# A decoder layer on one core: turned input halves in two buffers, the next input turned behind the first pair of scores

## The chip, the cores and the metric

The kernel runs on one core of a Trainium2 chip. The metric is the device time of one execution in microseconds; lower is better. The engines are TensorE (PE), VectorE (DVE), ScalarE (ACT), GpSimd (POOL) and SyncE (SP), which here only issues the transfers.

## The reference

Sixteen sequences of 256 tokens with 128 features go through one decoder layer with normalisation behind each sublayer:

```
x = layernorm(x + attention(x))           # 16 heads of 64, its own layernorm, 2 null keys per head,
                                          # l2-normed q and k, distance bias, causal mask
x = layernorm(x + cross_attention(x, ctx))  # 16 heads of 8, 64 context tokens
x = layernorm(x + h2)                     # h2 = (x W1 + b1) W2 + b2, no function between
```

What matters here is the first line's beginning: `xn` is the normalised input, and q, k, the scores of the null keys and the values are all products of `xn` with constant weights. The output projection is merged into the value weights ahead of the loop, so a head's values have 128 columns instead of 64.

## The kernel before, in words

The program runs over the 16 sequences (i = 0 to 15) in a Python loop that is unrolled in full. Each engine has its own instruction list, written out by hand in the function `iteration`; an engine works strictly in that order, and semaphores between the engines carry the dependences. Iteration i holds the self-attention of sequence i, and between its steps the projections of sequence i+1, the cross-attention and feed-forward of sequence i-1, and the first layernorm (LN1) of sequence i+2.

PSUM has eight banks: S0 to S2 for scores, T0 and T1 for turned probabilities, J0 and J1 for projections and small turns, and one for the attention's output. On PE, `take(bank, sem, value)` waits until the last content of a bank has been read, and notes which semaphore says that the new content has been read.

The steps around the change, for input n = i+1:

- DVE finishes LN1 (`ln1_end`, line 944) one iteration ahead, so that `xn` lies in SBUF.
- PE, `xn_turn(n)` (lines 497 to 502): two 128x128 transposes of `xn` into J0.
- DVE, `split_xnT(n)` (lines 947 to 953): two passes over the turned input in J0 make `xnT_hi` and `xnT_lo`, each 128x256 in the rounded type that PE multiplies fast; a product is then three matmuls, hi by hi, hi by lo and lo by hi (`split_product`, lines 439 to 443).
- PE, `project_qk(n, 0..7)` (line 504): eight chunks of 512 columns, in J0 and J1 by turns, three matmuls each; `project_nulls(n)` (518); `project_v(n, 0..7)` (528).

Chunks 6 and 7 of `project_v(i)` stand at the start of iteration i, and read the halves of input i. There is one buffer for each half, so `split_xnT(i+1)` must not begin before they are done, and it doesn't, because `xn_turn(i+1)` stands behind them on PE.

The order at the start of iteration i (lines 731 to 746 for PE, 1137 to 1151 for DVE, 1402 to 1413 for ACT):

- PE: scores(i, 0, 0), project_v(i, 6), scores(i, 0, 1), project_v(i, 7), xn_turn(i+1), project_qk(i+1, 0), scores(i, 1, 0), project_qk(i+1, 1) and (i+1, 2), scores(i, 1, 1), project_qk(i+1, 3), turn_probs(i, 0), turn_probs(i, 1), scores(i, 1, 2), turn_nulls(i, 0).
- DVE: mask_scores of query tile 0, chunks 0 and 1 (eight heads, line 1004), split_xnT(i+1), mask_scores of chunks 2 and 3, copy_qk(i+1, 0), null_shift(i, 0), then tile 1: chunk 0, copy_qk(i+1, 1), chunk 1, denominators(i, 0) (line 1015), chunk 2 and so on.
- ACT: copy_v(i, 6) (line 1304), the exponentials of tile 0, chunk 0 (four heads, line 1319), copy_v(i, 7), the exponentials of chunks 1, 2 and 3 (twelve heads), null_exponentials(i, 0) (line 1324), exponentials of tile 1, chunks 0 and 1, copy_qk(i+1, 2), chunks 2 and 3, copy_pnT(i, 0) (line 1329).
- POOL: norm_probs(i, 0) (line 1513): waits for all sixteen exponentials of tile 0 and for denominators(i, 0), then divides the probabilities in four chunks (line 1519). PE's turn_probs(i, c) (line 578) waits for its chunk.

Scores in a bank can be overwritten once DVE has masked what was there; denominators(i, 0) on DVE waits for null_exponentials(i, 0) of ACT.

Of the kernel before, what the change touches and what calls it, by code (L numbers as in the profile page):

```python
# [32 lines left out]
F32 = mybir.dt.float32  # L33
F32R = mybir.dt.float32r
ALU = mybir.AluOpType
# [3 lines left out]
P = 128  # L39
NB, SEQ = 16, 256  # L40
# [5 lines left out]
NN = H * NULLS  # L46
# [67 lines left out]
def program(nc, x, ctxT, gamma, w_q, w_kv, wqT, wvT, wout, nk, nvT, q_scale, k_scale,  # L114
            xwq, xwk, xwv, xbq, xbk, xbv, xwoT, xbo, w1b, w2T, b2, ident_in, dist_in, nullbias_in,
            hmask_in, hmask2_in, out):
    with ExitStack() as ctx:
        def sb(name, shape, dt=F32):
            return ctx.enter_context(nc.sbuf_tensor(name, shape, dt))
# [7 lines left out]
        psJ = [ctx.enter_context(nc.psum_tensor(f"psJ{k}", [P, 512], F32)) for k in range(2)]  # L127
# [4 lines left out]
        ident = sb("ident", [P, P])  # L132
# [4 lines left out]
        gam = sb("gam", [P, 1])  # L137
# [22 lines left out]

        xin = sb("xin", [P, NT, P])
        xn = sb("xn", [P, NT, P])
        xnT_hi = sb("xnT_hi", [P, SEQ], F32R)
        xnT_lo = sb("xnT_lo", [P, SEQ], F32R)
        qk = [sb(f"qk{t}", [P, 2 * HD]) for t in range(NT)]
        sq = sb("sq", [P, 2 * HD])
        ssq = sb("ssq", [P, NT, 2 * H])
# [261 lines left out]
        def _(pe):  # L429
# [3 lines left out]
            def take(bank, read_by, value):  # L433

                if bank in read:
                    need(pe, *read[bank])
                read[bank] = (read_by, value)

            def split_product(dst, hi, lo, whi, wlo):

                pe.matmul(dst, hi, whi, start=True, stop=False)  # L441
                pe.matmul(dst, hi, wlo, start=False, stop=False)  # L442
                return pe.matmul(dst, lo, whi, start=False, stop=True)  # L443
# [52 lines left out]

            def xn_turn(n):
                pe.wait_ge(xn_ready, n + 1)
                take('J0', xnT_split, n + 1)
                for t in range(NT):  # L500
                    mm = pe.transpose(psJ[0][:, P * t:P * (t + 1)], xn[:, t, :], ident[:])
                mm.then_inc(xnT_ready, 1)

            def project_qk(n, c):
                if c == 0:
                    pe.wait_ge(xnT_split, n + 1)
                if isinstance(n, int) and n == 0 and c < 4:
                    pe.wait_ge(wsplit_ready, c + 1)
                t, j = c // 4, c % 4
                if c in QK_ACT:  # L510
                    take(f'J{c % 2}', qk_copied_act, chunks_to(QK_ACT, n, c))
                else:
                    take(f'J{c % 2}', qk_copied_dve, chunks_to(QK_DVE, n, c))
                tok, col = slice(P * t, P * (t + 1)), slice(512 * j, 512 * (j + 1))
                split_product(psJ[c % 2][:], xnT_hi[:, tok], xnT_lo[:, tok],
                              wqk_hi[:, col], wqk_lo[:, col]).then_inc(qk_ready, 1)

            def project_nulls(n):
                if isinstance(n, int) and n == 0:
                    pe.wait_ge(wn_split, 1)  # L520
                take('J0', nullraw_copied, n + 1)
                for t in range(NT):
                    tok = slice(P * t, P * (t + 1))
                    mm = split_product(psJ[0][:, NN * t:NN * (t + 1)], xnT_hi[:, tok], xnT_lo[:, tok],
                                       wn_hi[:], wn_lo[:])
                mm.then_inc(nullraw_ready, 1)

            def project_v(n, c):
                t, j = c // 4, c % 4
                if isinstance(n, int) and n == 0 and c < 4:  # L530
                    pe.wait_ge(m_split, 2 * (c // 2) + 2)
                if c in V_ACT:
                    take(f'J{c % 2}', v_copied_act, chunks_to(V_ACT, n, c))
                else:
                    take(f'J{c % 2}', v_copied_dve, chunks_to(V_DVE, n, c))
                tok, col = slice(P * t, P * (t + 1)), slice(512 * j, 512 * (j + 1))
                split_product(psJ[c % 2][:], xnT_hi[:, tok], xnT_lo[:, tok],
                              m_hi[:, col], m_lo[:, col]).then_inc(v_ready, 1)

            def turn_qk(n, c):  # L540
# [181 lines left out]
            def iteration(i, w, g):  # L722


                d, a, c, e = stages(i)

                read['J0'] = (x2T_copied, i - 1) if e else (v_copied_act, chunks_to(V_ACT, i, 4))
                read['J1'] = (v_copied_act, chunks_to(V_ACT, i, 5))
                read['S0'], read['S1'] = (qT_copied, 2 * NT * (i + 1)), (kT_copied, 2 * NT * (i + 1))
                read['S2'] = (h2_added, i - 1)  # L730
                scores(i, 0, 0)
                project_v(i, 6)
                scores(i, 0, 1)
                project_v(i, 7)
                if a:
                    xn_turn(i + 1)
                    project_qk(i + 1, 0)
                scores(i, 1, 0)
                if a:
                    project_qk(i + 1, 1)  # L740
                    project_qk(i + 1, 2)
                scores(i, 1, 1)
                if a:
                    project_qk(i + 1, 3)
                turn_probs(i, 0)
                turn_probs(i, 1)
                scores(i, 1, 2)
                turn_nulls(i, 0)
                weigh_values(i, 0)
                turn_probs(i, 2)  # L750
                weigh_values(i, 1)
                scores(i, 1, 3)
                turn_probs(i, 3)
                weigh_values(i, 2)
                weigh_values(i, 3)
                weigh_nulls(i, 0)
                if c:
                    cross_scores(i - 1, 0)
                if a:
                    project_qk(i + 1, 4)  # L760
                    project_qk(i + 1, 5)
                    project_qk(i + 1, 6)
                if c:
                    cross_scores(i - 1, 1)
                if a:
                    project_qk(i + 1, 7)
                if not c:
                    context_kv()
                turn_probs(i, 4)
                turn_probs(i, 5)  # L770
                for k in range(4, PC):
                    weigh_values(i, k)
                    if k + 2 < PC:
                        turn_probs(i, k + 2)
                    if a and k == 5:
                        project_nulls(i + 1)
                    if w and k == 6:
                        merge_ffn(g)
                    if w and k == 8:
                        turn_ffn(g)  # L780
                    if k == 9:
                        turn_nulls(i, 1)
                weigh_nulls(i, 1)
                if c:
                    pe.wait_ge(y_added, NT * i + 1)
                    turn_cross_probs(i - 1, 0)
                    turn_cross_probs(i - 1, 1)
                for k in range(4):
                    if a and k < 3:
                        project_v(i + 1, k)  # L790
                    if k == 2:
                        cross_q(i)
                    if c and k == 0:
                        weigh_cross_values(i - 1, 0)
                        turn_cross_probs(i - 1, 2)
                        turn_cross_probs(i - 1, 3)
                    if c and k == 1:
                        weigh_cross_values(i - 1, 1)
                    if k == 1:
                        x1_turn(i)  # L800
                    if c and k == 3:
                        merge_cross_heads(i - 1)
                for k in range(4):
                    if a:
                        turn_qk(i + 1, 2 * k)
                        turn_qk(i + 1, 2 * k + 1)
                    if a and k < 3:
                        project_v(i + 1, 3 + k)
                    if a and c and k == 2:
                        x2_turn(i - 1)  # L810
                    if a and c and k == 3:
                        feed_forward(i - 1, g)
# [20 lines left out]
        def _(dve):  # L833
            steps = Steps(dve_step)
# [111 lines left out]

            def split_xnT(n):
                dve.wait_ge(xnT_ready, n + 1)
                steps.mark(dve.tensor_scalar(xnT_hi[:], psJ[0][:, 0:SEQ], gam[:], None, ALU.mult))
                steps.wait(dve)  # L950
                dve.scalar_tensor_tensor(out=xnT_lo[:], in0=psJ[0][:, 0:SEQ], scalar=gam[:],  # L951
                                         in1=xnT_hi[:].bitcast(F32), op0=ALU.mult,
                                         op1=ALU.subtract).then_inc(xnT_split, 1)

            def sum_squares(n, t, half):
# [701 lines left out]
```

## Time and profile before

| | |
|---|---|
| median of 3 runs | 1009.04 us (1008.38 to 1009.17) |
| the profiled execution, its own time | 1014.34 us |
| its span, from the first to the last instruction | 1012.20 us |
| mean granted TensorE clock, as a share of full speed | 0.969 |
| PE busy | 849.9 us (84%) |
| DVE busy | 802.7 us (79%) |
| ACT busy | 660.7 us (65%) |
| POOL busy | 425.7 us (42%) |
| transfers, mean | 15 GB/s |

How to read it: an engine's busy time is the sum of its instructions; what it lacks to the span are waits. A row of the timeline gives the start in us from the span's start, the duration, the engine, the line, and in brackets how long the engine had been idle before it and whose end released it. Matmuls overlap, so that their durations exceed the distance between their starts. Iterations take 58.4 and 59.2 us by turns; every second one also merges the weights of the feed-forward part. Transfers play no part in the stretch looked at: the next input has been loaded and normalised an iteration ahead.

### The profile page before, as it was taken

The page shows a single profiled execution, that of the slowest core. Times are in us where ns is not written, and L with a number is a line of the kernel's source. Part 1 is how long each engine was busy: PE and PEld are TensorE (multiplying, and loading weights), DVE is VectorE, ACT ScalarE, POOL GpSimd, SP SyncE. Part 2 cuts the span into 40 slices and gives each one's busy share as a digit, 9 for nine tenths or more (in the row PEclk, how much of TensorE's full clock was granted, in tenths as well). Part 3 has the DMA queues.
Part 4 walks back from the last instruction along what each step waited for, and adds up shares of the span by engine and source line. Part 5 has one row for each costly group of instructions (what it writes and reads, how often), then busy time and mean ns, then how long its engine had stood idle before and what let it go on. Part 6 is the DMA issues. An engine that isn't in the chain of part 4 may idle for free.

```text
span 1012.2 us, 18717 instructions
## 1 busy us (share of the span) xinstructions
PE 849.9 (84%) x6181; PEld 663.4 (66%) x6181; DVE 802.7 (79%) x2564; ACT 660.7 (65%) x1938; POOL 425.7 (42%) x356
## 2 busy tenths in 40 slices
PE   6898888888888898888889889888888888888774
PEld 5667666765766676576767657666765766676552
DVE  6665779788888978898897888788787988888545
ACT  4475767757685766767676675767667576766532
POOL 0244162543616253361635346173534617253431
PEclk9799999999999999999999999999999999999795
DMA  6000000000100000000100001000100001000000
GB/s 189 6 1 6 6 27 7 6 12 6 28 12 6 6 13 26 6 6 12 27 6 7 11 6 28 11 6 7 27 11 7 6 12 27 1 6 6 6 1 10
DMA packets 26414, 15.56 MB, mean 15 GB/s; under 512 B 4304, under 2 KB 25552, under 8 KB 26320
## 3 DMA queue, kind: packets, MB, share of 16 engines
q1 hardware_dynamic: 26320, 14.38, 5.0%
q8 instruction: 50, 0.82, 0.3%
q14 instruction: 44, 0.36, 0.1%
HBM read 12.27 MB, written 2.10 MB: 14 GB/s over the span
## 4 chain that ended last, share of the span: by engine, by line
PE 45%; DVE 25%; ACT 18%; issue 6%; POOL 4%; DMA 2%; DVEq 0%; ACTq 0%; POOLq 0%
PE psY L600 12%; ACT pr L1319 9%; PE psS L566 6%; PE psT L586 5%; PE psS L636 4%; ACT sq L1291 3%; POOL pr L1519 3%; PE psJ L441 3%; PE psS L548 3%; PE psJ L443 2%; PE psJ L442 2%; DVE xp L1061 2%; DVE xmax L1059 2%; DVE ssq L957 2%; ACT xpT L1367 2%
## 5 line engine op out<-in xcount | busy, mean ns | idle before, releaser
L1519 POOL TENSOR_TENSOR pr<-pr,rden 128x512 f32<-128x512 f32 x192 | 192.9, 1040 | 379.2 <-ACT pr L1319 195.8
L600 PE MATMUL psY<-val,pT 128*128 128x128 f32 x1536 | 206.5, 281 | 31.3 <-ACT pT L1334 23.7
L1319 ACT ACTIVATE pr<-pr,nmin 128x256 f32<-128x256 f32 (+1 forms) x512 | 225.3, 443 | 10.8 <-DVE nmin L1004 10.2
L600 PEld LDWEIGHTS psY<-val,pT 128*128 128x128 f32 x1536 | 186.6, 193 | 41.8 <-issue 22.2
L1004 DVE CUSTOM_DVE_ANT_0 pr<-psS,alibi,nullmin 128x256 f32<-128x256 f32 (+1 forms) x512 | 183.7, 414 | 26.4 <-PE psS L566 24.4
L1510 POOL TENSOR_TENSOR qk<-qk,rn 128x1024 f32<-128x1024 f32 x64 | 121.1, 1913 | 88.8 <-DVE x L870 50.2
L586 PE MATMUL psT<-ident,pr 128*128 128x128 f32 x768 | 116.9, 279 | 20.2 <-POOL pr L1519 20.2
L566 PE MATMUL psS<-kT,qT 64*128 64x256 f32 (+1 forms) x1024 | 111.7, 346 | 19.3 <-DVE nmin L1004 12.9
L586 PEld LDWEIGHTS psT<-ident,pr 128*128 128x128 f32 x768 | 88.9, 143 | 39.9 <-POOL pr L1519 32.7
L566 PEld LDWEIGHTS psS<-kT,qT 64*128 64x128 f32 x1024 | 78.2, 189 | 48.5 <-DVE nmin L1004 19.4
L1319 ACT ACTIVATION_READ_ACCUMULATOR pr<-pr,nmin 128x1 f32 x512 | 96.6, 189 | 0.0
L1304 ACT ACTIVATE val<-psJ 128x512 f32<-128x512 f32 x112 | 66.5, 594 | 25.6 <-PE psJ L443 25.1
L1059 DVE TENSOR_REDUCE xmax<-psS 128x8 f32<-128x512 f32 x64 | 43.9, 686 | 49.1 <-PE psS L636 49.1
L1334 ACT ACTIVATE pT<-psT 128x512 f32<-128x512 f32 x112 | 65.4, 585 | 26.3 <-PE psT L586 26.1
L957 DVE TENSOR_REDUCE ssq<-sq 128x16 f32<-128x1024 f32 x64 | 76.3, 1211 | 7.3 <-ACT sq L1291 5.9
L1283 ACT ACTIVATE qk<-psJ 128x512 f32<-128x512 f32 x80 | 47.5, 594 | 51.5 <-PE psJ L443 50.0
L441 PE MATMUL psJ<-wqk_hi,xnT_hi 128*128 128x512 f32 x128 | 61.9, 484 | 19.8 <-DVE xnT_lo L951 19.2
L1526 POOL TENSOR_TENSOR xp<-xp,xrden 128x1024 f32<-128x1024 f32 x32 | 60.9, 1902 | 29.2 <-DVE xrden L1068 28.5
L1367 ACT ACTIVATE xpT<-psT 128x512 f32<-128x512 f32 x64 | 37.7, 592 | 53.8 <-PE psT L660 53.7
L1028 DVE COPY pT<-psT 128x512 f32<-128x512 f32 x80 | 54.2, 677 | 21.6 <-PE psT L586 21.6
L548 PE MATMUL psS<-ident,qk 128*128 128x128 f32 x512 | 68.6, 278 | 2.3 <-DVE qT L994 2.3
L441 PEld LDWEIGHTS psJ<-wqk_hi,xnT_hi 128*128 128x128 f32 x128 | 24.9, 195 | 65.1 <-issue 31.5
(138 smaller groups left out, 1663.5 us busy)
## 6 DMA issues: line engine op xcount, KB each, us to landing
w1s<-w1b SPq DMA_DIRECT2D x8, 258.0 KB, 2.9
xin<-x SPq DMA_DIRECT2D x16, 128.0 KB, 2.1
xres<-x SPq DMA_DIRECT2D x16, 128.0 KB, 2.1
w2s<-w2T SPq DMA_DIRECT2D x8, 256.0 KB, 3.2
out<-x SPq DMA_DIRECT2D x16, 128.0 KB, 1.8
pr<-w_q SPq DMA_DIRECT2D x1, 512.0 KB, 3.8
pr<-w_kv SPq DMA_DIRECT2D x1, 512.0 KB, 5.0
pr<-wvT SPq DMA_DIRECT2D x1, 512.0 KB, 4.5
```

The source lines that it names most:

```text
L441: pe.matmul(dst, hi, whi, start=True, stop=False)
L548: mm = pe.transpose(psS[isk][:, P * j:P * (j + 1)], qk[t][:, col:col + P], ident[:])
L566: mm = pe.matmul(psS[score_bank(t, c)][:, keys * j:keys * (j + 1)], qT[r, h // 2, P * t:P * (t + 1)], kT[r, h // 2, 0:keys], start=True, s ...
L586: mm = pe.transpose(psT[c % 2][:, P * j:P * (j + 1)], pr[t][:, h, P * kt:P * (kt + 1)], ident[:])
L600: mm = pe.matmul(psY[t], pT[c % 4][:, P * j:P * (j + 1)], val[:, kt, P * h:P * (h + 1)], start=(blk == 0), stop=False)
L957: steps.mark(dve.tensor_reduce(ssq[:, t, H * half:H * (half + 1)], sq[:, HD * half:HD * (half + 1)].rearrange("p (h d) -> p h d", d=DH), A ...
L1004: dve.tensor_tensor_reduce(pr[t][:, h, :], psS[score_bank(t, c)][:, keys * j:keys * (j + 1)], alibi[:, h, SEQ - keys:SEQ], 1.0, nullmin[:, ...
L1304: act.activation(val[:, c // 4, 512 * (c % 4):512 * (c % 4) + 512], psJ[c % 2][:], ACT.Copy).then_inc(v_copied_act, 1)
L1319: act.activation(pr[t][:, h, :], pr[t][:, h, :], ACT.Exp, bias=nmin[:, t, h:h + 1], scale=-1.0, accum_out=dparts[:, t, h, 0:1]).then_inc(e ...
L1334: act.activation(pT[c % 4][:], psT[c % 2][:], ACT.Copy).then_inc(pT_copied_act, 1)
L1510: pool.tensor_tensor(v, v, rn[:, t, H * k:H * (k + 1)].unsqueeze(2).broadcast_to([P, H, DH]), ALU.mult).then_inc(qk_normed, 1)
L1519: pool.tensor_tensor(pr[t][:, hs, :], pr[t][:, hs, :], rden[:, t, hs].unsqueeze(2).broadcast_to([P, heads, P * (t + 1)]), ALU.mult).then_i ...
```

## The change

The halves of the turned input get two buffers each, used by n modulo 2. `xn_turn(i+1)` moves from behind project_v(i, 7) to the place right behind scores(i, 0, 0), and writes into J1 instead of J0; so does the reading in `split_xnT`. The order on DVE, ACT and POOL stays as it was. Since J1's last content is now the turned input, project_v(i, 7), the next user of J1, waits on PE until `split_xnT(i+1)` is done; project_qk(i+1, 0), the next user of J0, waits for the copy of project_v(i, 6), and still for the split itself.

```diff
--- before.py
+++ after.py
@@ -160,8 +160,8 @@
 
         xin = sb("xin", [P, NT, P])
         xn = sb("xn", [P, NT, P])
-        xnT_hi = sb("xnT_hi", [P, SEQ], F32R)
-        xnT_lo = sb("xnT_lo", [P, SEQ], F32R)
+        xnT_hi = [sb(f"xnT_hi{k}", [P, SEQ], F32R) for k in range(2)]
+        xnT_lo = [sb(f"xnT_lo{k}", [P, SEQ], F32R) for k in range(2)]
         qk = [sb(f"qk{t}", [P, 2 * HD]) for t in range(NT)]
         sq = sb("sq", [P, 2 * HD])
         ssq = sb("ssq", [P, NT, 2 * H])
@@ -496,9 +496,9 @@
 
             def xn_turn(n):
                 pe.wait_ge(xn_ready, n + 1)
-                take('J0', xnT_split, n + 1)
+                take('J1', xnT_split, n + 1)
                 for t in range(NT):
-                    mm = pe.transpose(psJ[0][:, P * t:P * (t + 1)], xn[:, t, :], ident[:])
+                    mm = pe.transpose(psJ[1][:, P * t:P * (t + 1)], xn[:, t, :], ident[:])
                 mm.then_inc(xnT_ready, 1)
 
             def project_qk(n, c):
@@ -512,7 +512,7 @@
                 else:
                     take(f'J{c % 2}', qk_copied_dve, chunks_to(QK_DVE, n, c))
                 tok, col = slice(P * t, P * (t + 1)), slice(512 * j, 512 * (j + 1))
-                split_product(psJ[c % 2][:], xnT_hi[:, tok], xnT_lo[:, tok],
+                split_product(psJ[c % 2][:], xnT_hi[n % 2][:, tok], xnT_lo[n % 2][:, tok],
                               wqk_hi[:, col], wqk_lo[:, col]).then_inc(qk_ready, 1)
 
             def project_nulls(n):
@@ -521,7 +521,7 @@
                 take('J0', nullraw_copied, n + 1)
                 for t in range(NT):
                     tok = slice(P * t, P * (t + 1))
-                    mm = split_product(psJ[0][:, NN * t:NN * (t + 1)], xnT_hi[:, tok], xnT_lo[:, tok],
+                    mm = split_product(psJ[0][:, NN * t:NN * (t + 1)], xnT_hi[n % 2][:, tok], xnT_lo[n % 2][:, tok],
                                        wn_hi[:], wn_lo[:])
                 mm.then_inc(nullraw_ready, 1)
 
@@ -534,7 +534,7 @@
                 else:
                     take(f'J{c % 2}', v_copied_dve, chunks_to(V_DVE, n, c))
                 tok, col = slice(P * t, P * (t + 1)), slice(512 * j, 512 * (j + 1))
-                split_product(psJ[c % 2][:], xnT_hi[:, tok], xnT_lo[:, tok],
+                split_product(psJ[c % 2][:], xnT_hi[n % 2][:, tok], xnT_lo[n % 2][:, tok],
                               m_hi[:, col], m_lo[:, col]).then_inc(v_ready, 1)
 
             def turn_qk(n, c):
@@ -729,11 +729,12 @@
                 read['S0'], read['S1'] = (qT_copied, 2 * NT * (i + 1)), (kT_copied, 2 * NT * (i + 1))
                 read['S2'] = (h2_added, i - 1)
                 scores(i, 0, 0)
+                if a:
+                    xn_turn(i + 1)
                 project_v(i, 6)
                 scores(i, 0, 1)
                 project_v(i, 7)
                 if a:
-                    xn_turn(i + 1)
                     project_qk(i + 1, 0)
                 scores(i, 1, 0)
                 if a:
@@ -946,10 +947,10 @@
 
             def split_xnT(n):
                 dve.wait_ge(xnT_ready, n + 1)
-                steps.mark(dve.tensor_scalar(xnT_hi[:], psJ[0][:, 0:SEQ], gam[:], None, ALU.mult))
-                steps.wait(dve)
-                dve.scalar_tensor_tensor(out=xnT_lo[:], in0=psJ[0][:, 0:SEQ], scalar=gam[:],
-                                         in1=xnT_hi[:].bitcast(F32), op0=ALU.mult,
+                steps.mark(dve.tensor_scalar(xnT_hi[n % 2][:], psJ[1][:, 0:SEQ], gam[:], None, ALU.mult))
+                steps.wait(dve)
+                dve.scalar_tensor_tensor(out=xnT_lo[n % 2][:], in0=psJ[1][:, 0:SEQ], scalar=gam[:],
+                                         in1=xnT_hi[n % 2][:].bitcast(F32), op0=ALU.mult,
                                          op1=ALU.subtract).then_inc(xnT_split, 1)
 
             def sum_squares(n, t, half):
```

## Rows read from the trace of the kernel before

**Rows 1.** The page, part 4: the chain that ended last, by engine.

```profile
PE 45%; DVE 25%; ACT 18%; issue 6%; POOL 4%; DMA 2%; DVEq 0%; ACTq 0%; POOLq 0%
```

**Rows 2.** The list of waits: total us, times, longest us.

```profile
DVE xnT_hi L949 <- PE psJ L501: 21.2, 15, 2.1
```

**Rows 3.** Timeline, PE, iteration 6: start us, us, engine, line, work [idle before <- releaser].

```profile
402.23 1.16 PE L566 MATMUL psS<-kT,qT 64*128 64x128 f32 x16 [0.56 <-DVE nmin L1004]
...
403.32 0.50 PE L441 MATMUL psJ<-m_hi,xnT_hi 128*128 128x512 f32 x1
...
404.12 0.38 PE L501 MATMUL psJ<-ident,xn 128*128 128x128 f32 x2
...
405.69 0.47 PE L441 MATMUL psJ<-wqk_hi,xnT_hi 128*128 128x512 f32 x1 [1.19 <-DVE xnT_lo L951]
...
406.77 1.13 PE L566 MATMUL psS<-kT,qT 64*128 64x256 f32 x8
...
411.07 0.40 PE L443 MATMUL psJ<-wqk_hi,xnT_lo 128*128 128x512 f32 x1
...
412.27 0.66 PE L586 MATMUL psT<-ident,pr 128*128 128x128 f32 x4 [0.81 <-POOL pr L1519]
...
413.27 0.66 PE L586 MATMUL psT<-ident,pr 128*128 128x128 f32 x4 [0.34 <-POOL pr L1519]
```

**Rows 4.** Timeline, DVE, iteration 6.

```profile
403.09 0.08 DVE L1004 DVE_READ_ACCUMULATOR2_ANT nmin<- 128x1 f32 x1
...
404.54 0.49 DVE L949 TENSOR_SCALAR xnT_hi<-psJ,gam 128x256 fp32r<-128x256 f32 x1 [1.37 <-PE psJ L501]
...
410.55 0.20 DVE L1017 TENSOR_REDUCE den<-dparts 128x16 f32<-128x48 f32 x1
```

**Rows 5.** Timeline, ACT and POOL, iteration 6.

```profile
404.32 0.60 ACT L1304 ACTIVATE val<-psJ 128x512 f32<-128x512 f32 x1 [0.47 <-PE psJ L443]
...
409.44 0.21 ACT L1324 ACTIVATE dparts<-nulld 128x32 f32<-128x32 f32 x1
...
411.18 4.03 POOL L1519 TENSOR_TENSOR pr<-pr,rden 128x512 f32<-128x512 f32 x4 [13.59 <-ACT pr L1319]
...
415.24 0.27 ACT L1329 ACTIVATE pnT<-psJ 32x128 f32<-32x128 f32 x1 [1.02 <-PE psJ L607]
```

**Rows 6.** Timeline, iteration 0, PE, ACT and DVE.

```profile
46.86 1.16 PE L566 MATMUL psS<-kT,qT 64*128 64x128 f32 x16 [2.14 <-DVE nmin L1004]
...
49.57 0.60 ACT L1304 ACTIVATE val<-psJ 128x512 f32<-128x512 f32 x1 [1.90 <-PE psJ L443]
...
49.99 0.48 DVE L949 TENSOR_SCALAR xnT_hi<-psJ,gam 128x256 fp32r<-128x256 f32 x1 [2.10 <-PE psJ L501]
...
54.68 0.21 ACT L1324 ACTIVATE dparts<-nulld 128x32 f32<-128x32 f32 x1
...
57.18 0.20 DVE L1017 TENSOR_REDUCE den<-dparts 128x16 f32<-128x48 f32 x1
```

**Rows 7.** Busy time by stretches: start:end us, length; engines; PEclk is the granted clock.

```profile
48.10:54.80 6.70, 5.51 (x17) 3.18 (x17) 3.84 (x20) 5.23 (x26) 0.00 (x0) 0.50 0.00 0
...
99.30:102.60 3.30, 3.30 (x15) 2.91 (x14) 0.99 (x2) 1.28 (x2) 0.00 (x0) 0.50 0.00 0
...
102.70:938.90 836.20, 717.19 (x5345) 561.59 (x5344) 699.16 (x2247) 577.16 (x1712) 372.47 (x308) 1.00 0.04 12
```

**Rows 8.** Timeline, PE, iterations 0 and 6: idle stretches and transposes.

```profile
93.12 0.44 PE L618 MATMUL psJ<-ident,x 128*128 128x128 f32 x2 [1.57 <-DVE x L870]
...
98.67 1.46 PE L548 MATMUL psS<-ident,qk 128*128 128x128 f32 x8 [2.31 <-DVE qT L994]
...
101.21 1.75 PE L548 MATMUL psS<-ident,qk 128*128 128x128 f32 x8
...
103.50 1.03 PE L548 MATMUL psS<-ident,qk 128*128 128x128 f32 x8
...
430.17 1.13 PE L600 MATMUL psY<-val,pT 128*128 128x128 f32 x8 [1.34 <-ACT pT L1334]
```

## The prediction

> **What bounds the kernel now.** I read the chain that ended last first: no engine owns it, PE, DVE and ACT hold 45, 25 and 18% [rows 1]. So a stall on one engine counts only if no other engine is late at the same place. Then the list of waits: in 15 iterations DVE stands 21.2 us in all before split_xnT because the turned input isn't there [rows 2]; PE waits in turn for the split before project_qk(i+1, 0), 1.19 us in iteration 6 [rows 3]. These are the two waits at which the change aims. Last the timeline of iteration 6 (399.6 to 458.0 us), engine by engine [rows 3 to 5]. The stretch from the split to turn_probs(i, 0) lies the same in iterations 1 to 14, to 0.03 us, so one stands for 14.
>
> What is to be seen there: DVE finishes the first eight maskings at 403.09, idles 1.37 us and splits at 404.54 [rows 4]. PE can't begin project_qk(7, 0) before 405.69 [rows 3]. The stretch ends in turn_probs(6, 0) at 412.27, which PE reaches 0.81 us too early and which waits for POOL [rows 3]; POOL starts at 411.18 [rows 5] because denominators(6, 0) starts on DVE at 410.55 [rows 4]. That step needs two things: DVE free, and null_exponentials(6, 0) of ACT, which starts at 409.44 and takes 0.21 [rows 5], so it is there at 409.69 (0.04 for the semaphore, my estimate from gaps of that size between such steps). DVE is the later one, by 0.86 us. The waits that the chain's view names for POOL point at ACT, but this sum shows that ACT had slack.
>
> **The change, part by part.**
>
> (a) The second pair of buffers for the halves costs no instruction. It only frees project_v(i, 6) and (i, 7), which still read input i, from the new split.
>
> (b) xn_turn moves ahead of project_v(i, 6). Its two transposes take 0.38 us [rows 3], so project_v(6, 6) starts up to that much later. scores(6, 0, 1) behind it waited 0.56 us for DVE anyway [rows 3], so PE loses nothing. ACT's copy and the first four exponentials shift by up to 0.38; ACT idles 0.47 us before its next copy [rows 5] and, by (c), will wait longer there. Cost: 0. No DMA and no queue is passed.
>
> (c) **The new wait.** project_v(i, 7) uses bank J1, which now holds the turned input, so it waits for the split. The split can follow the maskings at once: 403.09. From split to the first dependent matmul took 405.69 - 404.54 = 1.15 us [rows 3, 4], so project_v(6, 7) starts at 404.24 where it started at 403.32 [rows 3]: 0.92 us later. In ACT's order its copy stands between the first four exponentials and the other twelve. The copy goes from 404.32 [rows 5] to about 405.22 (0.90, since a product that starts behind a wait runs through 0.02 faster than one behind other matmuls), and everything behind it on ACT, up to null_exponentials, is back to back: 409.44 becomes 410.34, and its result is there at 410.59.
>
> (d) What the change gains: DVE is 1.45 us earlier, PE's project_qk(i+1, 0) comes at 405.01 (-0.68), and scores(i, 1, 0), which stood at 406.77 [rows 3], follows it at 405.81 (-0.96). DVE then reaches denominators(6, 0) near 409.3, but has to wait for ACT until 410.59. Before: 410.55. So the path that sets POOL's start moves by +0.04; I take +0.05. DVE's wait has only gone from the split to the denominators. Behind, ACT would be 0.9 late at copy_pnT(6, 0), before which it idles 1.02 us [rows 5]: covered, by 0.1, or somewhat more as it also lost 0.14 to a late masking. Bounds for the term of one iteration: 0 (ACT's path is never earlier, the wait excludes a gain) and +0.2. Over 14 iterations: +0.7, from 0 to +2.8. The last iteration has no next input and doesn't change.
>
> (e) Iteration 0 differs. Its LN1 of the next input is late, and denominators(0, 0) starts at 57.18 although ACT's part is there at 54.93 [rows 6]; so here DVE's path has 2.25 us of slack to give. The split goes from 49.99 to about 47.8; ACT's copy, 49.57 [rows 6], goes to between 49.9 (full clock) and 50.6 (half clock, as it ran before). Denominators then start at 55.3 to 56.3 instead of 57.18. I take -1.5; ends -1.9 and -0.8.
>
> (f) **TensorE's clock.** With (d), project_qk(i+1, 3), whose last matmul starts at 411.07 and lasts 0.40 [rows 3], ends 0.96 earlier, at 410.51, and turn_probs(i, 0) still waits for POOL, at 412.32. The idle stretch there grows from 0.80 to 1.81 us, and after a 0.66 us turn PE waits another 0.34 for POOL's next chunk [rows 3]: 2.15 idle of 2.8 us. [...] What one fall costs: eight transposes took 1.75 us at the lower level and 1.03 at the upper [rows 8], so a stretch of 3.3 us loses some 1.5 us of work. It would come from 413.5 on, where PE is busy without a gap up to 421 and on the path that sets the end; the POOL-paced gap covers some of it, so I take 1.3. How often: I take one iteration in three, 4.7 of 14, since 1.81 + 0.34 only just reaches what fell before. 4.7 x 1.3 = +6.1; ends 0 and about 8 x 1.5 = 12.
>
> [...]
>
> **The sum.** The profiled execution took 1014.34 us (span 1012.20), 5.30 above the median of 1009.04; the terms apply to both alike. Profiled: 1014.34 - 1.5 + 0.7 + 6.1 = 1019.6, so 1014.3 in the median.
>
> **The rivals.** Differences of 0.2% (2.0 us) are about what a measurement of this kernel can tell from none.
>
> 1. The forecast: gain given back at the denominators, clock falls in some iterations. 1014.3, own range 1010 to 1021. For it: the idle stretch of 1.81 + 0.34 us. Against: none so short was followed by a fall. Chance 0.58.
>
> 2. Gain given back, clock holds. 1009.04 - 1.5 + 0.7 = 1008.2, range 1007.2 to 1011. For it: 836 us at the upper level with idle stretches up to 1.34. Chance 0.29, of which 0.04 is slower by over 0.2% (the +0.2 end of (d)).
>
> 3. Faster. ACT doesn't hold DVE up, because the copy behind project_v(i, 7) isn't as late as (c) has it. The point that decides: ACT's result against DVE's arrival at denominators(i, 0), 410.59 against 409.3. If it went DVE's way, up to 1.24 us in 14 iterations is kept: -17.4 - 1.5, so 990; half of it 999. For it: the wait of rows 2 does vanish, all 21.2 us of it. Against: the twelve exponentials are back to back behind the copy, and the copy needs the split. Iteration 0 giving over 2 us alone belongs here too, 1007.0. Chance 0.08 in all.
>
> 4. ACT becomes the bound without cover: the 0.90 us reaches the end in full, because project_v(i, 7) is later still or ACT's 1.02 us of slack isn't there. 14 x 0.9 = 12.6, with -1.5: 1020. Against: the 0.86 us of slack at the denominators is in every one of the 14 iterations. Chance 0.05.
>
> That the change doesn't do what it says: the turn might wait itself in J1 (last reader: the copy of project_v(i, 5)) or for the normalised input. Both are long there in iterations 1 to 14; in iteration 0 the turn does wait for the normalised input, at about 45.9 us, which (e) contains.
>
> **How the numbers follow.** The likeliest case gives 1014.3. The range of 1007.3 to 1020.5 holds cases 1 and 2 nearly whole and leaves out case 3 and the far end of 1 and 4, some 0.15. Slower by over 0.2%: 0.56 of case 1, 0.04 of case 2, 0.05 of case 4: 0.65. Within: 0.27. Faster: 0.08.
>
> **What the profile after would show.** Right: DVE no longer idles before the split; PE waits about 0.85 us before project_v(i, 7) instead of before project_qk(i+1, 0); ACT's idle time before that copy grows from 0.47 to some 1.2 us; DVE idles about 1.2 us before denominators(i, 0), waiting for null_exponentials; POOL's start stands as far behind the start of scores(i, 0, 1) as now (411.18 - 402.23 = 8.95 us); PE's idle time before turn_probs(i, 0) near 1.8 us, and a granted clock at half in several short stretches between 100 and 940 us, with longer iterations just there. Wrong: POOL starting over 0.3 us earlier in each iteration (case 3) or later (case 4), or a clock that holds over that whole stretch (case 2).

## The result, and the profile after

The changed kernel took 1022.92 us in the median of four runs (1018.95 to 1023.93), the kernel before 1009.11 beside it: ratio 1.013, 95% interval 1.010 to 1.016. It is slower, by 13.8 us, more than the forecast 5 us, and 2.4 us above the range. The profiled execution is the run of 1018.95 us, the quickest of the four.

Iteration 6 in its timeline, to be held against [rows 3] to [rows 5]. Its last masking before the split starts 0.20 us later in the span than before (403.29 against 403.09), so read distances:

```profile
403.29 0.48 DVE L950 TENSOR_SCALAR xnT_hi<-psJ,gam 128x256 fp32r<-128x256 f32 x1
...
404.34 0.50 PE L441 MATMUL psJ<-m_hi,xnT_hi 128*128 128x512 f32 x1 [0.75 <-DVE xnT_lo L952]
...
405.36 0.60 ACT L1305 ACTIVATE val<-psJ 128x512 f32<-128x512 f32 x1 [1.15 <-PE psJ L443]
...
410.24 0.40 PE L443 MATMUL psJ<-wqk_hi,xnT_lo 128*128 128x512 f32 x1
410.47 0.21 ACT L1325 ACTIVATE dparts<-nulld 128x32 f32<-128x32 f32 x1
410.72 0.20 DVE L1018 TENSOR_REDUCE den<-dparts 128x16 f32<-128x48 f32 x1 [1.16 <-ACT dparts L1325]
...
411.35 4.03 POOL L1520 TENSOR_TENSOR pr<-pr,rden 128x512 f32<-128x512 f32 x4 [13.57 <-DVE rden L1020]
412.45 0.66 PE L586 MATMUL psT<-ident,pr 128*128 128x128 f32 x4 [1.81 <-POOL pr L1520]
...
413.44 0.66 PE L586 MATMUL psT<-ident,pr 128*128 128x128 f32 x4 [0.34 <-POOL pr L1520]
...
415.42 0.27 ACT L1330 ACTIVATE pnT<-psJ 32x128 f32<-32x128 f32 x1 [0.32 <-PE psJ L607]
```

DVE no longer idles before the split. PE waits for the split before project_v(i, 7) instead, 0.75 us; ACT waits 1.15 us for that product; DVE now stands 1.16 us before the denominators, waiting for ACT's null exponentials; and PE idles 1.81 us before turn_probs(i, 0). Up to POOL's start nothing is gained: it comes 8.06 us after the start of the split, which is now where the last of the eight maskings ends, and before it came 411.18 - 403.09 = 8.09 us after that point [rows 4, 5]. ACT's slack at copy_pnT fell from 1.02 to 0.32 us.

Up to this point all fourteen iterations are alike again. Iteration 2 is one in which the clock fell:

```profile
174.28 0.66 PE L586 MATMUL psT<-ident,pr 128*128 128x128 f32 x4 [1.81 <-POOL pr L1520]
175.28 0.72 PE L586 MATMUL psT<-ident,pr 128*128 128x128 f32 x4 [0.34 <-POOL pr L1520]
175.93 2.08 PE L566 MATMUL psS<-kT,qT 64*128 64x256 f32 x8
177.94 0.39 PE L607 MATMUL psJ<-ident,pnn 128*32 128x128 f32 x1
178.12 1.55 PE L600 MATMUL psY<-val,pT 128*128 128x128 f32 x8
```

The scores take 2.08 instead of 1.13 us. Busy time by stretches, with the granted clock in the column after the five engines:

```profile
175.90:179.00 3.10, 3.10 (x15) 2.25 (x15) 1.06 (x6) 1.67 (x7) 1.32 (x2) 0.50 0.00 0
179.30:295.20 115.90, 99.15 (x743) 77.92 (x743) 98.17 (x311) 79.15 (x234) 52.15 (x43) 1.00 0.05 13
295.40:298.50 3.10, 3.10 (x17) 2.37 (x14) 1.48 (x8) 1.96 (x9) 0.89 (x1) 0.50 0.00 0
298.80:472.60 173.80, 148.40 (x1111) 116.45 (x1111) 147.66 (x466) 118.53 (x349) 78.72 (x65) 1.00 0.04 11
472.90:476.00 3.10, 3.10 (x17) 2.37 (x14) 1.54 (x8) 1.99 (x8) 0.85 (x1) 0.50 0.02 5
```

A granted clock of 0.50 in short stretches, where before the same part of the span had 1.00 throughout [rows 7]. One lasts some 3.4 us (0.51 in the mean from 175.8 to 179.2, 1.00 behind it). In this execution there is one such stretch in iteration 0 and six in iterations 1 to 14, each right behind turn_probs(i, 0). What one costs is read from ACT's copy of the turned x1, one per iteration:

```profile
213.28 0.39 ACT L1340 ACTIVATE x1T<-psJ 128x256 f32<-128x256 f32 x1 [1.10 <-PE psJ L618]
...
272.40 0.39 ACT L1340 ACTIVATE x1T<-psJ 128x256 f32<-128x256 f32 x1 [1.10 <-PE psJ L618]
...
332.38 0.39 ACT L1340 ACTIVATE x1T<-psJ 128x256 f32<-128x256 f32 x1 [1.10 <-PE psJ L618]
...
391.49 0.39 ACT L1340 ACTIVATE x1T<-psJ 128x256 f32<-128x256 f32 x1 [1.10 <-PE psJ L618]
...
449.86 0.39 ACT L1340 ACTIVATE x1T<-psJ 128x256 f32<-128x256 f32 x1 [1.10 <-PE psJ L618]
```

The distances are 59.12, 59.98, 59.11 and 58.37. The second and the fourth are iterations of the same kind (the kernel before had 58.39 to 58.43 there); the second holds the stretch at 295 us. A fall costs 1.56 us on average. An iteration without one is 0.03 us shorter than before.

The other three runs have a mean granted clock of 0.959 where this one has 0.964 and most runs of the kernel before 0.975. At 0.959, 2 x 0.041 x 1021 = 84 us lie at half clock, at 0.975 it is 50 us: 34 us more, some ten stretches of 3.4 us, at 1.56 us each 15 to 16 us. That is the loss. It is an estimate from mean clocks, since the three slower executions have no trace. One at their clock has: the changed kernel with a hidden memset, further down, took 1023.01 us at 0.959, and its trace has ten such stretches, one in iteration 0 and nine in iterations 1 to 14.

### The profile page after: what moved, and what is told of

The parts are those of the page before. It is cut to its first block, busy times and chain, and to the rows that moved or that the text cites. A ratio compares the mean times of both kernels' runs of the same rounds, so it can differ in the third digit from the quotient of the medians.

```text
span 1016.8 us, 18718 instructions
## 1 busy us (share of the span) xinstructions
PE 851.5 (84%) x6181; PEld 666.3 (66%) x6181; DVE 803.7 (79%) x2564; ACT 658.8 (65%) x1938; POOL 425.9 (42%) x356
## 4 chain that ended last, share of the span: by engine, by line
PE 45%; DVE 27%; ACT 17%; issue 6%; POOL 4%; DMA 2%; DVEq 0%; ACTq 0%; POOLq 0%
PE psY L600 13%; ACT pr L1320 7%; PE psT L586 5%; PE psS L566 4%; ACT sq L1292 4%; PE psS L636 4%; POOL pr L1520 3%; PE psJ L441 3%; DVE pr L1005 3%; PE psS L548 3%; PE psJ L443 2%; DVE xp L1062 2%; PE psJ L442 2%; DVE xmax L1060 2%; ACT xpT L1368 2%
## 5 line engine op out<-in xcount | busy, mean ns | idle before, releaser
L600 PE MATMUL psY<-val,pT 128*128 128x128 f32 x1536 | 211.3, 285 | 30.3 <-ACT pT L1335 22.6
L600 PEld LDWEIGHTS psY<-val,pT 128*128 128x128 f32 x1536 | 191.4, 197 | 40.7 <-issue 22.2
L566 PE MATMUL psS<-kT,qT 64*128 64x256 f32 (+1 forms) x1024 | 117.0, 359 | 12.7 <-DVE nmin L1005 7.7
L586 PEld LDWEIGHTS psT<-ident,pr 128*128 128x128 f32 x768 | 89.6, 143 | 55.5 <-POOL pr L1520 48.1
L441 PE MATMUL psJ<-m_hi,xnT_hi 128*128 128x512 f32 x128 | 61.9, 484 | 11.4 <-DVE xnT_lo L952 10.6
L1292 ACT ACTIVATE sq<-qk 128x1024 f32<-128x1024 f32 x64 | 65.6, 1051 | 1.3 <-DVE ssq L964 1.3
```

The lines of the kernel that those rows point to most:

```text
L566: mm = pe.matmul(psS[score_bank(t, c)][:, keys * j:keys * (j + 1)], qT[r, h // 2, P * t:P * (t + 1)], kT[r, h // 2, 0:keys], start=True, s ...
L586: mm = pe.transpose(psT[c % 2][:, P * j:P * (j + 1)], pr[t][:, h, P * kt:P * (kt + 1)], ident[:])
L600: mm = pe.matmul(psY[t], pT[c % 4][:, P * j:P * (j + 1)], val[:, kt, P * h:P * (h + 1)], start=(blk == 0), stop=False)
L1292: act.activation(sq[:, col], qk[t][:, col], ACT.Square).then_inc(qk_squared, 1)
```

## The experiments

Two theories stood against each other, and by chance both give 14 us. **Clock theory**: the wait only moved and costs nothing; the loss is the clock that falls behind the longer idle stretch. **Delay theory**: the 0.9 us by which project_v(i, 7) and ACT are late reaches the end in each of 15 iterations. All ratios are to the kernel before on the same chip.

**Filling the idle stretch.** On the changed kernel:

```diff
+            def fill(k):
+                for _ in range(k):
+                    pe.matmul(psT[1][:], m_hi[:, 0:P], m_hi[:, 0:512], start=True, stop=True)
...
+                fill(4)
                 turn_probs(i, 0)
```

> The changed kernel with four extra products (128x512, of constant weights, into bank T1, which is free there; the results are overwritten) on PE right before turn_probs(i, 0), in the stretch in which PE idles 1.81 us. Four take about 0.95 us and delay nothing, since PE still comes before POOL. Clock theory (the loss is TensorE's clock falling behind that idle stretch, about 1.56 us each time): no falls between 100 and 930 us, so 1008 to 1010. Delay theory (the 0.9 us by which project_v(i, 7) and ACT are late reaches the end, 15 x 0.9 = 13.5): unchanged, 1021 to 1024.

Measured: 1007.14 us, ratio 0.998 (0.996 to 1.000). The products stand in the stretch, and turn_probs is not later:

```profile
405.16 1.09 PE L580 MATMUL psT<-m_hi 128*128 128x512 f32 x4
407.15 0.66 PE L590 MATMUL psT<-ident,pr 128*128 128x128 f32 x4 [0.91 <-POOL pr L1525]
```

All waits of the changed kernel are still there, DVE's 1.19 us before the denominators too; only the clock differs (1.00 in the mean from 103 to 934 us, with no fall), and the 15.8 us are gone. This decides for the clock theory.

**Control**: the same four products in the kernel before.

> Control: the four extra products in the kernel before, at the same place, where PE idles 0.81 us and no fall comes between 100 and 930 us. They take about 0.95 us, so PE comes 0.1 us late to turn_probs(i, 0) in 15 iterations: 1009 to 1011. If the products helped in another way than by the clock, it would be clearly under 1009.

Measured: 1007.78 us, ratio 0.997 (0.996 to 0.999). The products bring a little here too, 1.4 us. It doesn't lie in the main stretch: the profile has no fall between 103 and 934 us, like that of the kernel before, and its iterations there last 58.39 to 58.42 and 59.13 to 59.17 us, also as before. So it comes from the ends of the span. Nine of its ten runs have a mean granted clock of 0.977 to 0.980, where most of the kernel before have 0.975; why the ends differ, no run here shows. Of the 15.8 us above, up to 1.4 are of this kind.

**The idle stretch without the change.** On the kernel before:

```diff
                     if k == 1:
+                        steps.mark(dve.memset(idle_pad[:], 0.0))
                         denominators(i, 0)
```

`idle_pad` is a new buffer of 128x1024 that nobody reads.

> The kernel before, with one memset of 128x1024 (about 1.07 us, into a buffer that nobody reads) on DVE ahead of denominators(i, 0). It makes POOL late by that much and stretches PE's idle time before turn_probs(i, 0) from 0.8 to about 1.85 us, without anything of the change. Clock theory: 15 or 16 x 1.05 = 16 for the delay itself, plus about nine falls of 1.56 = 14: near 1039. Without falls: 1025.

Measured: 1047.48 us, ratio 1.036 (1.033 to 1.039), 38 us. The memset took 0.91 us, where I had 1.07. turn_probs starts 1.01 us later behind the split than before, behind an idle stretch of 1.83 us. The two turns and what follows:

```profile
422.82 0.66 PE L587 MATMUL psT<-ident,pr 128*128 128x128 f32 x4 [1.83 <-POOL pr L1521]
...
423.82 1.11 PE L587 MATMUL psT<-ident,pr 128*128 128x128 f32 x4 [0.34 <-POOL pr L1521]
```

Sixteen delays of 1.01 make 16. The remaining 22 are the falls: its trace has one in 13 of the iterations 1 to 14, one of them of double length, and 14 x 1.56 = 22. So the fall belongs to the idle stretch, not to the changed banks or order. It came more often than the nine I expected. These iterations last 61.4 us in the mean, and with one iteration left out the falls start 61.4 or 61.5 us apart, always at about the same place; why nearly every iteration is hit here, the runs don't show.

**The hidden wait.** The same memset in the changed kernel:

> The changed kernel with the same memset at the same place. DVE idles 1.17 us there, waiting for null_exponentials(i, 0). Theory: the memset is hidden, the same time as the changed kernel, 1019 to 1024, and the start of POOL is not later. If DVE set POOL's start, it would be 1039.

Measured: 1022.57 us, ratio 1.012 (1.009 to 1.014), as the changed kernel. The memset is hidden, as the rows say:

```profile
410.06 0.91 DVE L1153 MEMSET idle_pad<- 128x1024 f32 x1 [0.16 <-issue]
...
411.06 0.20 DVE L1019 TENSOR_REDUCE den<-dparts 128x16 f32<-128x48 f32 x1
```

DVE has the time that the change took out of its wait before the split; ACT holds the step. 38 us in one kernel and nothing in the other, for the same instruction, is the exchange of the later path at denominators(i, 0).

**ACT's order.** On the changed kernel:

```diff
-                copy_v(i, 7)
                 exponentials(i, 0, (1,))
+                copy_v(i, 7)
```

> The changed kernel, with ACT's copy of project_v(i, 7) one place later, behind the exponentials of chunk 1. ACT no longer stands before that copy; null_exponentials(i, 0) then ends about 1.3 us earlier, POOL starts about 1.25 us earlier, and PE's idle stretch before turn_probs(i, 0) shrinks from 1.81 to about 0.6 us. Theory (gain was given back at denominators(i, 0), and the clock fell): the gain returns and the falls go, 1009 - 14 x 1.25 = 990 to 995. Rival (POOL's start is not what sets the iteration, the loss is elsewhere): 1005 or more.

Measured: 990.44 us, ratio 0.982 (0.980 to 0.984).

```profile
394.41 0.58 ACT L1305 ACTIVATE val<-psJ 128x512 f32<-128x512 f32 x1
...
397.98 0.23 ACT L1325 ACTIVATE dparts<-nulld 128x32 f32<-128x32 f32 x1
398.24 0.20 DVE L1018 TENSOR_REDUCE den<-dparts 128x16 f32<-128x48 f32 x1
...
399.98 0.66 PE L586 MATMUL psT<-ident,pr 128*128 128x128 f32 x4 [0.61 <-POOL pr L1520]
```

ACT no longer waits for the product, POOL starts 1.2 us earlier, every iteration is 1.24 us shorter than before (57.18 and 57.92), PE idles 0.61 us, and no fall is left between 100 and 910 us. One exchanged line makes of a loss of 14 us a gain of 19.

**The turn in another bank.** On the changed kernel:

```diff
-                take('J1', xnT_split, n + 1)
+                take('T1', xnT_split, n + 1)
```

with the transposes and both passes of the split on psT[1], which is free there; project_v(i, 7) then waits for nobody.

> The changed kernel, but the input is turned into bank T1 instead of J1, so project_v(i, 7) doesn't wait for the split, and ACT gets its product at the old time. Theory: POOL starts 0.8 us earlier than before (ACT's part of denominators(i, 0) is the later one), so 1009 - 14 x 0.8 = 998 if the clock holds; the idle stretch before turn_probs(i, 0) would be about 1.4 us, between the 1.34 that never brought a fall and the 1.81 that does, so some falls are possible, up to 1008. Delay theory: the lateness is gone, 997, no falls.

Measured: 1000.98 us, ratio 0.991 (0.988 to 0.994), but one run of 994.99 and three of 1000.9 to 1001.4. The traced one is the first:

```profile
399.31 0.23 ACT L1325 ACTIVATE dparts<-nulld 128x32 f32<-128x32 f32 x1
399.57 0.20 DVE L1018 TENSOR_REDUCE den<-dparts 128x16 f32<-128x48 f32 x1 [0.54 <-ACT dparts L1325]
...
401.30 0.66 PE L586 MATMUL psT<-ident,pr 128*128 128x128 f32 x4 [1.44 <-POOL pr L1520]
```

Iterations are 0.83 us shorter than before, and with 1.44 us of idle time it has no fall; its mean granted clock is 0.977. The other three have 0.970, 14 us more at half clock, four stretches' worth: 4 x 1.56 = 6.2, the gap between them. That is argued and not shown, since these three have no trace, and the mean clock also counts the ends of the span: the profiled execution of the kernel before has 0.969 without a fall in the main stretch [rows 7]. The next run tests it.

> The turn in bank T1, with the four extra products before turn_probs(i, 0). The turn in T1 alone took 995.0 in one execution, whose profile shows no fall in the main stretch, and about 1001 in the others, with 1.44 us of idle time. Clock theory: the 6 us between them are some four falls, so with the products all executions lie at 995 to 996. Otherwise the spread stays.

Measured: 996.36 us (992.88 to 997.29), ratio 0.985 (0.981 to 0.989), granted clock 0.975 or more in all four. No run near 1001 is left, as it should be if those were falls; with four runs each this supports the reading and doesn't prove it.

**Both.** The turn in T1 and ACT's order:

> The turn in T1 and ACT's copy of project_v(i, 7) behind the exponentials of chunk 1. Both paths into denominators(i, 0) are then early: DVE about 0.3 us earlier than with the turn in J1, since scores(i, 1, 0) no longer stands behind the late project_v(i, 7). Expected 986 to 990; if ACT or DVE has another bound there, 990 as with the order of ACT alone.

Measured: 989.54 us, ratio 0.980 (0.977 to 0.983), the same as ACT's order alone within the intervals. Iterations of 57.14 and 57.88 us are only 0.04 shorter: with ACT's result early, ACT and DVE reach the denominators together in both kernels, and the freed bank has nothing left to give.

**Buffers alone.**

> Only the first part of the change: two buffers for each half, the turn in its old place and in J0. Every theory: no instruction differs in cost or order, 1009 as before. Another time would say that the place of the data in SBUF matters.

Measured: 1009.2 us, ratio 1.0005 (0.999 to 1.002): nothing.

**How much idle time.** Fewer products before turn_probs(i, 0) on the changed kernel:

> One extra product: idle about 1.6 us. Clock theory: some falls, fewer than the nine to ten of the changed kernel: 1011 to 1020. If a fall needed only the place and not the length, 1022 as without it.

Measured: 1019.56 us, ratio 1.008 (1.005 to 1.012); idle 1.57 us; seven falls in its trace.

> The changed kernel with two extra products instead of four before turn_probs(i, 0): the idle stretch goes from 1.81 to about 1.35 us, with 0.46 us of matmuls ahead of it. Clock theory: in the kernel before, 1.34 us never brought a fall, in the turn by T1 1.44 brought about four; so none or few, 1007 to 1012.

Measured: 1018.71 us, ratio 1.008 (1.005 to 1.011). A miss: with 1.34 us, a length that never brought a fall in the kernel before [rows 8], there are six in its trace, one of them here:

```profile
409.54 0.63 PE L580 MATMUL psT<-m_hi 128*128 128x512 f32 x2
411.52 0.66 PE L590 MATMUL psT<-ident,pr 128*128 128x128 f32 x4 [1.34 <-POOL pr L1525]
412.52 1.05 PE L590 MATMUL psT<-ident,pr 128*128 128x128 f32 x4 [0.34 <-POOL pr L1525]
413.50 2.08 PE L566 MATMUL psS<-kT,qT 64*128 64x256 f32 x8
```

So the longest stretch can't be what decides. Nor do both idle stretches added up order the kernels by one trace each: with the turn in T1 they are 1.44 and 0.34 us, and that trace has no fall behind the turns of iterations 0 to 14. The last run keeps the longest stretch and fills the second one:

```diff
                 fill(2)
                 turn_probs(i, 0)
+                fill(1)
                 turn_probs(i, 1)
```

> Two extra products before turn_probs(i, 0), as in the kernel that took 1018.7, and one more between turn_probs(i, 0) and turn_probs(i, 1), in PE's second idle stretch of 0.34 us. The longest idle stretch stays at 1.34 us. If the longest stretch decides over a fall, the time stays at 1018 to 1019. If all idle time around the two turns counts together, most falls go, and it takes 1008 to 1014.

Measured: 1009.17 us, ratio 1.000 (0.999 to 1.002), and no fall over the whole main stretch:

```profile
406.46 0.66 PE L590 MATMUL psT<-ident,pr 128*128 128x128 f32 x4 [1.35 <-POOL pr L1526]
406.87 0.47 PE L580 MATMUL psT<-m_hi 128*128 128x512 f32 x1
407.45 0.66 PE L590 MATMUL psT<-ident,pr 128*128 128x128 f32 x4
```

```profile
103.00:935.00 832.00, 719.92 (x5350) 564.32 (x5348) 698.45 (x2236) 574.91 (x1714) 374.69 (x310) 1.00 0.04 12
```

0.23 us of products in a gap of 0.34 us is worth 9.5 us by the medians and 7.7 by the ratios, so what PE does in the second gap counts too. (Three of the ten runs took 1012.0 to 1012.8 us with a mean clock of 0.970, and two of the 13 runs of the kernel before beside them 1012.5 and 1014.4 at 0.971 and 0.969; none of these has a trace.) Whether the third product has to stand in that gap, or would do as much ahead of the first turn, no run tests.

## Why the prediction was wrong

(a) to (c) held. Two buffers cost nothing; the turn's place cost PE nothing; project_v(i, 7) came 1.05 us behind the split where I had 1.15, and ACT's wait grew from 0.47 to 1.15 us (forecast 1.2). The 0.02 us that (c) takes off for a product behind a wait are the 0.94 of project_qk(7, 0) before (405.69 to 406.63) against the 0.96 of project_v(6, 7) (403.32 to 404.28); behind its new wait the latter took 0.98 (404.34 to 405.32), so nothing came off.

(d) held: the gain at the split is given back in full at denominators(i, 0), where DVE waits 1.16 us (forecast 1.2). The term of +0.05 us per iteration measured -0.03. The memset and ACT's order show that this is where the step is set.

(e) failed. It was worth nothing. I took -1.5 us for iteration 0 from the profiled execution. It ran 48.1 to 54.8 us at half clock [rows 7], and the late denominators(0, 0) [rows 6] were due to that: in the trace with buffers alone, whose instructions are those of before, they start 6.00 us behind the split, as in every other iteration, and not 7.19. The slack was a property of one execution, 5.3 us above the median, and not of the kernel. Besides, iteration 0 of the changed kernel has its own fall.

(f) had the mechanism and the idle stretch to 0.01 us (1.81), and mis-sized both factors. A fall costs 1.56 us, not 1.3: 3.4 us at half clock lose at most 1.7 us of work, and nearly all of that reached the end, where I had let the POOL-paced gap cover some. The number was the larger miss. No run shows the 4.7; it was an estimate, from holding 1.81 + 0.34 us against the idle stretches of the trace of before: 2.14 and 2.31 us, behind which the clock was at 0.50 [rows 6 to 8], and 1.57 us [rows 8], behind which it stayed at 1.00 (in the mean of 92.0 to 98.6 us of that trace). Instead the traced run had six in iterations 1 to 14 and the trace with the hidden memset nine; with iteration 0 that is seven and ten, and the clock of the other runs also gives about ten. I had called 1.81 + 0.34 barely enough; the runs with two and three products show that 1.34 + 0.34 is enough too, and that filling the shorter gap ends it. Which measure of PE's work around the turns decides stays open. With 10 x 1.56 and no term for iteration 0 the sum is 1009.0 + 15.6 - 0.4 = 1024, with eight falls 1021.

A turn between the two idle stretches didn't keep the clock up: the falls at 175.9, 295.4 and 472.9 us came behind 1.81 and 0.34 us with a turn of 0.66 us between them. Why some of the equal iterations fell and others didn't, no run shows.

Of the rivals, case 2 (clock holds) is out by 15 us, case 3 (faster) isn't this kernel but the one with ACT's order exchanged, at 990 as worked out there, and case 4 names a time near the measured one for a wrong reason: the four products take the loss away and leave every delay.

## What to carry to other kernels

When a wait is removed, work out for the step where the paths meet which one is later then; here the freed 1.37 us of DVE were worth nothing until ACT's copy stood one place further back, and 19 us afterwards. Ask also what an engine does with the time that it gains: PE came early to a step paced by POOL, its idle stretch there grew from 0.81 to 1.81 us, and the granted clock fell to 0.50 behind it in seven of 15 iterations of the traced run. A term read from one execution should be looked up in a quiet iteration, or its granted clock checked, before it is used.

## What the runs showed of the hardware

Idle stretches of 1.34 us followed by 0.34 us, with four transposes (0.66 us) between and four behind them, had TensorE's granted clock fall to 0.50 in six of 15 iterations (trace of the kernel with two products); with one 128x512 product more, in the shorter gap, it stayed at 1.00 from 103 to 935 us. In the trace with the turn in T1, 1.44 and 0.34 us had no fall behind the turns of 15 iterations. Behind the stretches of 1.34 us ahead of line 600 in the kernel before [rows 8] there was none from 102.7 to 938.9 us. A fall lasted 3.4 us and cost 1.56 us of time. Executions of nearly the same work differ in their number: seven in the trace of the changed kernel (1018.95 us, clock 0.964), ten in that with the hidden memset (1023.01 us, 0.959). With the turn in T1 it is none in the one trace (994.99 us) and, only by the granted clock, about four in the others (up to 1001.36). A matmul of the rounded halves with 512 columns took 0.23 us (from the start at 407.58 to the next at 407.81 in the trace of the changed kernel), eight of unrounded values with 128 columns (line 600, at 415.21) 1.06 us, so 0.53 for 512.
